# A layer's middle twelve slots written out instead of looped, on four engines

## The edit

The helper that runs a layer's slots on PE, ScalarE, VectorE and GpSimd used a hardware loop over six pairs of slots. It is now a Python loop at build time: each of the twelve slots is written into each engine's program with its number as a constant. The operations, their order, the semaphores and what each wait stands for are the same. The loop of the cross-attention's slots and the loop in the DMA queue's program stay loops.

```diff
             T0 = L * NB
             slot(T0, 0, 0, first=True, behind=0)
             slot(T0 + 1, 1, 1, behind=1)
-            with eng_fori(0, (NB - 4) // 2) as pair:
+            for pair in range((NB - 4) // 2):
                 n = pair * 2 + 2
                 slot(T0 + n, n, 0)
                 slot(T0 + n + 1, n + 1, 1)
             slot(T0 + NB - 2, NB - 2, 0, last_front=True)
             slot(T0 + NB - 1, NB - 1, 1, front_on=False)
```

## What the kernel has to compute

```python
def attn_layer(x, Wqkv, qs, ksc, Wo):
    q, k, v = split(x @ Wqkv)                  # 16 heads of 64
    q, k = l2norm(q) * qs, l2norm(k) * ksc
    q = q * cos * scale + rotate_half(q) * sin * scale
    k = k * cos / scale + rotate_half(k) * sin / scale
    return local_attention(q, k, v) @ Wo       # softmax over the own and the previous window
for i in range(6):
    x = attn_layer(shift_tokens(x), Wqkv[i], q_scale[i], k_scale[i], Wo[i]) + x
    x = ffn_layer(shift_tokens(x), ln_g[i], ln_b[i], W1[i], b1[i], W2[i], b2[i]) + x
```

## Baseline

| what | value |
|---|---|
| time, median of 3 runs | 1879.1 us (1877.21 to 1880.45) |
| profiled execution, its own time | 1882.15 us |
| profiled execution, span of its trace | 1880.4 us |
| busy PE, VectorE (DVE), ScalarE (ACT), GpSimd (POOL) | 92%, 86%, 73%, 71% of the span |
| instructions in the trace | 85094, of them 33584 matmuls and 33584 weight loads |
| chain that ended last | PE 46%, DVE 28%, issue 13%, ACT 7%, POOL 5% |
| DMA queues that load instructions | q8: 108 packets, 1.77 MB; q14: 42 packets, 0.34 MB |
| mean granted TensorE clock | 0.988 of full speed |

### One profiled run, no edit

One profiled execution on the slowest core, in us unless ns is written; L12 is line 12 of the kernel. 1 busy time (PEld: TensorE's weight loads), 2 busy tenths in 40 slices (PEclk: granted clock), 3 DMA queues, 4 the chain that ended last, 5 costly groups with the idle time before them and its releaser, 6 DMA issues.

```text
span 1880.4 us, 85094 instructions
## 1 busy us (share of the span) xinstructions
PE 1735.8 (92%) x33584; PEld 1367.0 (73%) x33584; DVE 1622.8 (86%) x3868; ACT 1379.9 (73%) x3701; POOL 1329.8 (71%) x1226
## 2 busy tenths in 40 slices
PE   5999789999999998899998999998899998899997
PEld 3455467777777887787786778787787877777776
DVE  5788789999599998699996799996799995899995
ACT  3788668777677876678786677776677776677775
POOL 3555578788388887588885678884788883788882
PEclk9899899999999999999999999999999999999999
DMA  5000011111121111211111211110211110211111
GB/s 132 6 6 4 19 60 36 45 34 36 33 72 35 34 45 25 68 49 34 34 37 33 69 36 43 37 35 24 80 37 34 39 42 24 70 40 40 34 36 49
DMA packets 59088, 77.47 MB, mean 41 GB/s; under 512 B 16608, under 2 KB 31674, under 8 KB 57914
## 3 DMA queue, kind: packets, MB, share of 16 engines
q1 hardware_dynamic: 58938, 75.36, 15.2%
HBM read 22.63 MB, written 1.05 MB: 13 GB/s over the span
## 4 chain that ended last, share of the span: by engine, by line
PE 46%; DVE 28%; issue 13%; ACT 7%; POOL 5%; DVEq 1%; SPq 1%; DMA 0%; ACTq 0%; POOLq 0%
DVE by_sin L1088 8%; PE y_ps L524 8%; DVE by_cos L1088 7%; PE tr_ps L465 5%; PE proj_ps L455 5%; DVE sumsq L1100 5%; PE s_ps L476 5%; PE pv_ps L506 4%; PE s_ps L698 3%; ACT square L817 3%; PE proj_ps L457 3%; PE proj_ps L456 3%; POOL p_sb L1534 2%; PE proj_ps L684 2%; DVE z_stage L1294 1%
## 5 line engine op out<-in xcount | busy, mean ns | idle before, releaser
L1510 POOL TENSOR_TENSOR qk<-by_cos,by_sin 128x512 f32<-128x512 f32 x388 | 497.3, 1282 | 196.5 <-DVE by_sin L1088 196.4
L1517 POOL TENSOR_TENSOR qk<-qk,inv_norm 128x512 f32<-128x512 f32 x388 | 404.7, 1044 | 72.8 <-ACT inv_norm L823 59.6
L1088 DVE TENSOR_TENSOR by_cos<-proj_ps,tab 128x512 f32<-128x512 f32 x364 | 246.4, 677 | 43.2 <-ACT square L817 41.9
L455 PE MATMUL proj_ps<-w_hi,x_hi 128*128 128x512 f32 x546 | 261.0, 478 | 20.7 <-DVE by_sin L1088 18.3
L817 ACT ACTIVATE square<-proj_ps 128x512 f32<-128x512 f32 x364 | 216.8, 596 | 65.3 <-PE proj_ps L457 56.3
L1100 DVE TENSOR_REDUCE sumsq<-square 128x8 f32<-128x512 f32 x388 | 257.9, 665 | 0.0
L465 PE MATMUL tr_ps<-ident,qk 128*128 128x128 f32 x1544 | 239.8, 278 | 18.3 <-ACT x_hi L811 10.5
L1088 DVE TENSOR_TENSOR by_sin<-proj_ps,tab 128x512 f32<-128x512 f32 x364 | 247.0, 679 | 0.0
L1523 POOL TENSOR_TENSOR s_sb<-s_sb,row_max 128x512 f32<-128x512 f32 x192 | 207.2, 1079 | 42.5 <-DVE row_max L1119 41.0
L829 ACT ACTIVATE k_T<-tr_ps 128x512 f32<-128x512 f32 x193 | 115.4, 598 | 157.0 <-PE tr_ps L465 157.0
L465 PEld LDWEIGHTS tr_ps<-ident,qk 128*128 128x128 f32 x1544 | 177.5, 145 | 63.8 <-POOL qk L1517 46.6
(11 more groups left out here) (173 smaller groups left out, 4167.6 us busy)
## 6 DMA issues: line engine op xcount, KB each, us to landing
arena<-v SPq DMA_DIRECT2D x388, 130.0 KB
w_raw<-in_L_ffn_Wqkv SPq DMA_DIRECT2D x7, 1536.0 KB, 6.6
wo<-in_L_ffn_Wo SPq DMA_DIRECT2D x7, 512.0 KB, 4.0
w_raw<-in_L_ffn_W SPq DMA_DIRECT2D x7, 341.0 KB, 6.0
c_in<-in_ctx SPq DMA_DIRECT2D x16, 64.0 KB, 1.8
xn<-in_fside_BxS SPq DMA_DIRECT2D x1, 1024.0 KB, 6.7
out<-z SPq DMA_DIRECT2D x4, 256.0 KB, 3.1
w<-in_L_ffn_W SPq DMA_DIRECT2D x12, 64.0 KB
```

The source lines that it names most:

```text
L455: pe.matmul(ps[:], x_hi[:], w_hi[:, col], start=True, stop=False)
L1088: return dve.tensor_tensor(dst[:, c % 2, :].rearrange("p (h d) -> p h d", d=DH), ps, tb, ALU.mult)
L1510: pool.tensor_tensor(heads(qk[:, c, :]), heads(by_cos[:, c % 2, :]), heads(by_sin[:, c % 2, :])[:, :, ::-1, :], ALU.add).then_inc(qk_added, 1)
L1517: pool.tensor_tensor(ap, ap, inv_norm[:, c, :].unsqueeze(2).to_broadcast([128, 8, DH]), ALU.mult).then_inc(qk_ready, 1)
```

## Timing with the edit

The kernel now needs 0.8% less time.

The changed kernel takes 1862.06 us (median of 6 runs, 1858.67 to 1869.95) against 1878.15 us (median of 6 runs, 1873.88 to 1882.34). The ratio is 0.992, with a 95% interval of 0.9896 to 0.9945. It is faster, by 16.1 us or 0.8% between the medians.

The account below looks back on a forecast made before the run. The prediction took VectorE's own work, about 14.1 us of a 14.3 us slot, as the floor. Savings of 12.2 and 3.2 us made 15.4, counted as 13, giving 1866 us, between 1856 and 1880.

Parts of the forecast that it names:

- The hand-offs: Looped slots, projection to square and square to rotation: gaps shrink to 0.02 us each, saving 12.2 us over 72 slots.
- The jump back: TensorE's loop, before the even slot's scores: 0.09 us on the chain per jump, 3.2 us for 36.
- VectorE's floor: Middle twelve slots: VectorE's unchanged work sets about 14.1 us per slot, so 15.4 us saved was counted as 13.
- Late code: TensorE's longer code stops every second slot for 0.94 us: 34 us lost, 1900 us; chance of slower 0.17.
- mostly without a stop: Written-out slots 14, 15, 0 and 1 already run TensorE's code one after the other, mostly without stopping.

## Review

### Why the prediction was right, and where some of its steps were wrong

**The cause.** The kernel is faster by 16.1 us because, in the loop, the first square of a slot on ScalarE and the first rotation on VectorE had the wait that ends last not on themselves but on a register instruction of the engine's sequencer in front of them. With constants the sequencer's instruction in front carries the other wait, which is over early. On the path from TensorE's projection over ScalarE's square to VectorE's rotation this cost 0.08 and 0.09 us in each of 72 slots (gaps of 0.10 and 0.11 us against 0.02 us). With only ScalarE and VectorE written out the kernel took 1862.19 us, a ratio of 0.9933 (0.9902 to 0.9963), the same as with all four (1862.06 us, 0.992); with only TensorE written out it took 1889.63 us, a ratio of 1.0066 (1.0035 to 1.0096).

**The hand-offs, 12.2 us: right.** The prediction took the two gaps to shrink as far as in a slot that was already written out, and they did, in all 72 slots. With ScalarE and VectorE alone written out the median round of two slots fell from 28.61 to 28.23 us, 13.7 us over the 36 rounds. It put the gaps down to the arithmetic on the loop's register; the traces show that the place of the wait matters, as other squares of the same loop come behind such arithmetic too and start 0.02 us after their projection's signal.

**The jump back, 3.2 us: near in size, by luck.** The prediction counted 0.09 us of TensorE's time for each of 36 jumps of the loop. With TensorE alone written out the round stayed where it was (28.64 against 28.61 us): 0.16 us less before the scores of a round, 0.12 us more in its output projections. With all four engines written out a round is 28.16 us, 0.07 us less than with ScalarE and VectorE alone, 2.5 us over 36 rounds; the medians of the times do not show it (1862.06 and 1862.19 us), TensorE and GpSimd were not told apart in this, and what brings it stays open.

**The 2.4 us taken off as hidden behind VectorE's floor: wrong.** The prediction took VectorE's idle time of 0.20 us per slot for all the room there was, and its other work for a fixed floor, and so reduced a sum of 15.4 us to 13. The rounds gave 16.2 us by their medians and the time fell by 16.1 us. Both readings failed. The idle mark had understated the wait: by the distance between starts, VectorE waited 0.28 us for the square before and still waits some 0.18 us (0.78 us from the start of the row maximum to that of the rotation, where 0.60 us is usual), though the profile marks no idle time there any more. And the floor itself fell: some 0.05 us of a slot that looked like VectorE's own work went with the loop, at three places where an operation now starts sooner after the one before it (0.15 to 0.13, 0.61 to 0.59 and 0.72 to 0.71 us between starts, medians of the twelve slots); it does so with ScalarE and VectorE alone written out as well. The rotation starts 0.02 us after the square ends, so the path still runs through TensorE and ScalarE.

**Late code: the danger was real, its price was read from a wrong row.** The prediction's case for slower was that TensorE's longer code arrives late, at 0.94 us a stop and 34 us in all. The 0.94 us ahead of the scores of a layer's slot 0 is in both kernels alike, so it prices nothing that the change adds. The stops that do come with new code lie nearly all within the scores, and each ends 1.1 to 1.6 us after a packet of instructions has landed: 7 in the profiled execution before (10.0 us), 9 after (10.4 us), 14 (20.6 us) with TensorE alone written out, where the kernel was 12.5 us slower (1889.63 against 1877.16 us). That written-out slots run "mostly without a stop" was right for the changed kernel: the stops moved into the middle slots, but their sum hardly grew. Why the same code of TensorE stops more often beside looped engines stays open.

The packets that load this code agree in size with the Trainium skill, "Runtime: NRT & Kernel Launch", section "Instruction fetch mechanics", which has the instruction memory refilled in blocks of 16 KiB: 263 packets of the changed kernel moved 4.31 MB, 16.4 KB each. The same section says that "The cost of crossing a 16 KiB boundary is one DMA tail-bump, mostly hidden." By the count of stops the trace agrees, 9 for 263 packets; but each that shows costs 0.4 to 1.8 us. The section also holds that kernels prefer full unrolling because a taken branch can force a fetch. For TensorE the runs here say otherwise: looped, its later rounds have no stop of over 0.4 us (108 packets in all), and written out alone it made the kernel slower by 0.66%.

### What to carry to other kernels

Look at what a loop costs engine by engine, at the hand-offs on the path: compare the gap from one engine's end to the next one's start in a looped stretch with the same gap in a written-out one, and see whether the wait that ends last stands on the operation itself or on an instruction ahead of it. Write out the engines whose gaps shrink. Here those were ScalarE and VectorE, with few instructions; TensorE, which has most of them, can keep its loop at the same time (1862.19 against 1862.06 us). An idle mark in a timeline is a lower bound of a wait: compare the distance between starts with that of the same operation elsewhere.

### What the runs showed of the hardware that was not expected

TensorE stopped for 0.4 to 2.2 us, mostly in the midst of small matmuls, where its code ran for the first time, at the same few places in the program in several runs, and not in repeated rounds of a loop. In all 50 stops of the six profiled executions a 16 KB packet of instructions had landed 1.1 to 1.6 us before TensorE went on; a moment picked at random has a landing at that distance in 4 to 9 of 100 cases, by the packets' times. By this the stops are waits for code that had not arrived, though no run moved the code to see the stops move with it. Taking most of the copies' load off the DMA engines did not end this: with copies of one row in place of 64, seven stops of 1.1 to 1.9 us were left.

An operation's two waits are not alike. On the instruction of the sequencer ahead of the operation the wait that ends last cost 0.10 us from the signal to the start of the square, on the operation itself 0.02 us.
